# Sixteen token groups and eight expert blocks sent with a later landing awaited between GpSimd's dispatches

## The chip, the cores and the metric

The kernel runs on 1 core of one Trainium2 chip. The metric is the time of one execution on the device, in microseconds (us). Before the change it is 459.59 us, the median of 3 runs (458.38 to 463.1).

## What is computed

8192 tokens (128 graphs of 64 nodes, 128 features) go through a layer norm and a graph attention, and then through a layer norm and a mixture of 8 experts of which each token uses 2. Cut to what matters:

```python
def _L0_ffn_ref(x, Wg, bg, W1, b1, W2, b2):
    gate_scores = jnp.einsum('bsd,ed->bse', x, Wg) + bg
    topk_scores, topk_idx = jax.lax.top_k(gate_scores, K)        # K = 2 of E = 8
    topk_probs = jax.nn.softmax(topk_scores, axis=-1)
    combine = jnp.sum(topk_probs[..., None] * jax.nn.one_hot(topk_idx, E), axis=-2)
    for e in range(E):
        h = jax.nn.relu(jnp.einsum('bsd,hd->bsh', x, W1[e]) + b1[e])   # H = 512
        y = jnp.einsum('bsh,dh->bsd', h, W2[e]) + b2[e]
        out = out + combine[..., e:e + 1] * y
...
x = x + _L0_gnn_ref(_layernorm(x), adj, L0_gnn_W, L0_gnn_a)   # attention over 64 nodes, then elu
x = x + _L0_ffn_ref(_layernorm(x), ...)
```

All values are 32-bit floats, and so is the output.

## The kernel before

The tokens are worked in 16 groups of 512 (`GROUP`, 4 tiles of 128, `SUB`). The **token stage** is a software pipeline over these groups (`by_steps`): attention on TensorE, ScalarE and VectorE, the second norm (`xn2`), the gate, the choice of two experts, and for each token two slot numbers in a table in HBM, `expert_slots`, which has a region for each expert.

GpSimd writes the rows into that table. For each group its `step` (L503) waits for the slot numbers (`slot_ok`) and for the rows (`rowx_ok`), and issues eight indirect DMAs at L514, four tiles for the first choice and four for the second; each writes 128 rows of 130 floats to the places that 128 numbers name. They count up two semaphores, `rows_out[q][0]` and `rows_out[q][1]`: the first three and the other five, by `PARTS` (L49). Before the fifth dispatch GpSimd waits for the first semaphore (L513). `q` is the group's parity: there are two buffers of rows and of slot numbers. They are used again only when both semaphores of the group two before are full; this is waited for by SyncE's copy of `xn2` into the rows (`pass_on`, L427 to L440), and by VectorE before it writes the weights (`first_weight`, L999, the reciprocal at L1005) and the slot numbers (`write_slots`, L869). `rows_sent` (L344) is the wait for both semaphores.

In the **expert stage** blocks of 512 rows of one expert are loaded from `expert_slots` and run through the two matmul layers, each in three passes of high and low halves (L1425 to L1441). There are 36 blocks here. The first eight (two for each of the experts 0 to 3, `SURE_BLOCKS`) need only the first 11 groups, so TensorE starts on them while the last groups still pass through the token stage (`drain`); the others need all rows. The result of a block is turned round on TensorE (`transpose_y`), and VectorE multiplies it with the token's weight into one of four buffers (`weigh`, L1123; the multiplication is L1130). Before it takes a buffer again it waits until the four sends of the block before in that buffer have landed (`scattered[b]`, L1129). `weigh` of a block stands in VectorE's program ahead of the casts of the block after next (`halve`, first cast of a block at L1139), which TensorE needs for its second layer; TensorE's `transpose_y` of the next block needs the `weigh` too.

GpSimd sends each weighed block to `moe_rows` in HBM with four indirect DMAs (`send_rows`, L521, issued at L530). All of GpSimd's work is in one order: 16 groups of L514, then the sends of block 0, 1, 2 and so on. The sends of 28 blocks stand in a loop of `QUADS` = 7 turns of four blocks (L540 to L542), the others in the two loops behind it. In the end SyncE reads `moe_rows` back in two planes, the sums are made on VectorE, TensorE and GpSimd, and ScalarE's queue writes the output.

Of the kernel before, what the change touches and what calls it, by code (L numbers as in the profile page):

```python
# [19 lines left out]
SUB = 4  # L20
GROUP = SUB * P
GROUPS = TOKENS // GROUP
# [9 lines left out]
FULL = TOKENS // GROUP  # L32
BUFS = 4
QUADS = 7
POOL_SUMS = 4
PE_SUMS = 7
PE_FIRST = 4
# [8 lines left out]
META = 4  # L46
LOADS = 4
LEAD = 2
PARTS = (3, 2 * SUB - 3)  # L49
FIRST = 1  # L50
HIGH, LOW = 14, 15

# [25 lines left out]
def gnn_moe_kernel(nc, x, adj, w, wt, a, wg_t, bg, w1_t, b1_t, w2_t, b2_t, consts, out):  # L78
    ctx = ExitStack()
    with ctx:  # L80
# [3 lines left out]
        def sem(name):  # L84
            return ctx.enter_context(nc.semaphore(name))
# [116 lines left out]
        def moe_in(k, g):  # L202
            free = E if k == 0 else E - 1
            home = ((w1_raw, w2_raw), (w1_hi, w1_lo, w2_hi))[k][g // free][:, g % free]
            return home.bitcast(F32) if len(home.shape) == 2 else home.bitcast(F32).rearrange("p c d -> p (c d)")
# [129 lines left out]
        scattered = [sem(f"scattered{b}") for b in range(BUFS)]  # L335
# [8 lines left out]
        def rows_sent(eng, q, n):  # L344

            for half in range(2):
                eng.wait_ge(rows_out[q][half], 16 * PARTS[half] * n)

# [7 lines left out]
        def by_steps(eng, step, end=GROUPS + STAGES - 1):  # L356

            def at(t):  # L360
                step(t, [t - n if 0 <= t - n < GROUPS else None for n in range(STAGES)], t % 2, t // 2)

            for t in range(end):
                at(t)
# [5 lines left out]
        def pairs_and_rest(eng):  # L370

            eng.wait_ge(pairs_ok, 1)
            return [eng.value_load(until_i[0:1, E + n:E + n + 1], min_val=1, max_val=most) for n, most in ((0, 2 * E), (1, 2))]

        def all_sent(eng, pairs, rest):

            for b in range(2):
                eng.wait_ge(scattered[b], pairs * (16 * SUB) + 16 * SUB * QUADS)
            eng.wait_ge(scattered[2], rest * (16 * SUB) + 16 * SUB * QUADS)
            eng.wait_ge(scattered[3], 16 * SUB * (QUADS + 1))  # L380

# [7 lines left out]
        def sure_row(i):  # L389

            return i // 2 * CAP + i % 2 * GROUP
# [9 lines left out]
        def _(sp):  # L401
# [25 lines left out]
            def pass_on(m, q):  # L427

                g = 2 * m + q
                xn2_due, sent0, sent1, passed = [v if isinstance(v, int) else nc.snap(v) for v in  # L430
                                                 (SUB * g + SUB, 16 * PARTS[0] * m, 16 * PARTS[1] * m, 32 * g)]

# [54 lines left out]
        @block.gpsimd  # L487
        def _(pool):
            nc.gpsimd.memset(adj_i[:, :], 0).then_inc(int_zeros, 1)
            nc.gpsimd.memset(pad_rows[:, :, :, :], 0.0).then_inc(row_zeros, 1)  # L490
            pool.wait_ge(c_cst, 16)
            pool.wait_ge(row_zeros, 1)
            nc.gpsimd.tensor_copy(pad_rows[:, 0, :, ID].bitcast(I32), cst[:, C_PAD:C_FULL]).then_inc(pads_ok, 1)
            nc.gpsimd.tensor_scalar(pad_rows[:, 1, :, ID].bitcast(I32), cst[:, C_PAD:C_FULL], float(GROUP), None, ALU.add).then_inc(pads_ok, 1)
            pool.wait_ge(pads_ok, 2)
            for n in range(LOADS):
                pool.wait_ge(x_in[n], 16 * (GROUPS // LOADS))
            for i in range(SURE_BLOCKS):
                nc.gpsimd.dma_start(slots[sure_row(i):sure_row(i) + GROUP, :].rearrange("(p s) r -> p s r", s=SUB),
                                    pad_rows[:, i // 2 % 2, :, :]).then_inc(sure_out, 16)  # L500
            pool.wait_ge(sure_out, 16 * SURE_BLOCKS)

            def step(t, groups, q, m):  # L503
                gr = groups[4]
                if gr is not None:

                    pool.wait_ge(slot_ok, gr + 1)
                    pool.wait_ge(rowx_ok, 32 * (gr + 1))
                    pool.sem_inc(stood, 1)
                    for k in range(2):  # L510
                        for j in range(SUB):
                            if k * SUB + j == SUB:
                                pool.wait_ge(rows_out[q][0], 16 * PARTS[0] * (gr // 2 + 1))  # L513
                            nc.gpsimd.indirect_dma_start(  # L514
                                out=slots, out_offset=bass.IndirectOffsetOnAxis(
                                    ap=slot_i[q][:, k * SUB + j:k * SUB + j + 1], axis=0),
                                in_=rows[q][:, k, j, :], in_offset=None).then_inc(rows_out[q][k * SUB + j >= PARTS[0]], 16)

            by_steps(pool, step)

            def send_rows(i, b, landings=()):  # L521

                pool.wait_ge(ys_ok, i + (FIRST + 2))
                pool.sem_inc(stood, 1)
                for t in range(SUB):
                    if t == SUB // 2 and landings:
                        for of, sent in landings:
                            pool.wait_ge(scattered[of], sent * (16 * SUB))
                        pool.sem_inc(landed, 1)
                    nc.gpsimd.indirect_dma_start(  # L530
                        out=moe_rows, out_offset=bass.IndirectOffsetOnAxis(ap=ysi[b][:, t:t + 1], axis=0),
                        in_=ys[b][:, t, :], in_offset=None).then_inc(scattered[b], 16)

            def pool_sum(g):

                pool.wait_ge(moe_got[g], 16)
                x2 = x_all[:, g, :, :].rearrange("p s d -> p (s d)")
                nc.gpsimd.tensor_tensor(x2, x2, moe_in(0, g), ALU.add).then_inc(pool_sum_ok, 1)

            with pool.Fori(0, QUADS) as m:  # L540
                for b in range(BUFS):
                    send_rows(BUFS * m + b, b)  # L542
            for b in range(BUFS - 1):
                pool.wait_ge(scattered[b], QUADS * (16 * SUB))
            pool.sem_inc(landed, BUFS * QUADS - 1)
            pairs, rest = pairs_and_rest(pool)
            with pool.Fori(0, pairs) as n:

                send_rows(2 * n + BUFS * QUADS, 0, ((3, QUADS), (1, n + QUADS)))
                send_rows(2 * n + (BUFS * QUADS + 1), 1, ((0, n + (QUADS + 1)),))  # L550
            with pool.Fori(0, rest) as r:
                send_rows(2 * pairs + r + BUFS * QUADS, 2, ((1, pairs + QUADS), (2, r + QUADS)))
            send_rows(2 * pairs + rest + BUFS * QUADS, 3)
            pool.wait_ge(scattered[2], (rest + QUADS) * (16 * SUB))
            pool.sem_inc(landed, 1)
            pool_sum(GROUPS - POOL_SUMS)
            pool.wait_ge(scattered[3], (QUADS + 1) * (16 * SUB))
            pool.sem_inc(landed, 1)
            for g in range(GROUPS - POOL_SUMS + 1, GROUPS):
                pool_sum(g)  # L560
# [228 lines left out]
        def _(dve):  # L789
# [333 lines left out]
            def weigh(i, b, sent):  # L1123

                kept = (i + META) & (META - 1)
                dve.wait_ge(meta_ok, i + FIRST + 1)
                dve.wait_ge(yt_ps, i + 2)
                if later(sent):
                    dve.wait_ge(scattered[b], sent * (16 * SUB))  # L1129
                nc.vector.tensor_tensor(ys[b][:, :, :], tiles(ps_yt), meta[:, bass.ds(kept, 1), :, 0].rearrange("p n t -> p (n t)")  # L1130
                                        [:, :, None].to_broadcast([P, SUB, D]), ALU.mult)
                nc.vector.tensor_copy(ysi[b][:, :], meta[:, bass.ds(kept, 1), :, 1].rearrange("p n t -> p (n t)").bitcast(I32)
                                      ).then_inc(ys_ok, 1)
# [128 lines left out]
            def low_sum(g):  # L1262

                dve.wait_ge(moe_got[g], 16)
                x2 = x_all[:, g, :, :].rearrange("p s d -> p (s d)")
                nc.vector.tensor_tensor(x2, x2, moe_in(0, g), ALU.add).then_inc(sum_ok, 1)
# [3 lines left out]
            weigh(2 * pairs + rest + BUFS * QUADS, 3, QUADS)  # L1270
            for g in range(PE_FIRST + PE_SUMS, GROUPS - POOL_SUMS):
                low_sum(g)
            for g in range(GROUPS):
# [3 lines left out]
                if g in pe_groups:  # L1277
                    dve.wait_ge(pe_sum_ok, g - PE_FIRST + 1)
                    low = sum_banks[g - PE_FIRST][:, :]
                elif g >= GROUPS - POOL_SUMS:  # L1280
                    dve.wait_ge(pool_sum_ok, g - (GROUPS - POOL_SUMS) + 1)
                else:
                    dve.wait_ge(sum_ok, GROUPS - POOL_SUMS - PE_SUMS)
                nc.vector.tensor_tensor(x2, low, moe_in(1, g), ALU.add).then_inc(final_ok, 1)
# [258 lines left out]
```

## Time and profile before

| | |
|---|---|
| median of 3 runs | 459.59 us (458.38 to 463.1) |
| the profiled execution | 460.2 us |
| its span, first to last instruction | 458.4 us |
| mean granted TensorE clock | 0.963 |
| busy: TensorE (PE), VectorE (DVE), ScalarE (ACT), GpSimd (POOL) | 413.9, 358.8, 320.2, 288.8 us |
| dispatches L514 | 128, 127.7 us busy, 68.8 us idle just before them |
| sends L530 | 144 (40, 40, 32 and 32 by buffer) |

Times within the span are counted from its start. In a timeline a row has start, duration, engine, line, operation, output and inputs; the square bracket is the time in which the engine did nothing just before, and what ended it ("issue": nothing that the profile shows). "DMA to landing" counts from the start of the instruction that issues a DMA until its semaphore is full; it is given only where the records of a DMA are complete. The granted clock is 1.00 at 2.4 GHz and 0.50 at 1.2 GHz.

### The profile page before, as it was taken

The page shows a single profiled execution, that of the slowest core. Times are in us where ns is not written, and L with a number is a line of the kernel's source. Part 1 is how long each engine was busy: PE and PEld are TensorE (multiplying, and loading weights), DVE is VectorE, ACT ScalarE, POOL GpSimd, SP SyncE. Part 2 cuts the span into 40 slices and gives each one's busy share as a digit, 9 for nine tenths or more (in the row PEclk, how much of TensorE's full clock was granted, in tenths as well). Part 3 has the DMA queues.
Part 4 walks back from the last instruction along what each step waited for, and adds up shares of the span by engine and source line. Part 5 has one row for each costly group of instructions (what it writes and reads, how often), then busy time and mean ns, then how long its engine had stood idle before and what let it go on. Part 6 is the DMA issues. An engine that isn't in the chain of part 4 may idle for free.

```text
span 458.4 us, 9053 instructions
## 1 busy us (share of the span) xinstructions
PE 413.9 (90%) x2231; PEld 312.0 (68%) x2246; DVE 358.8 (78%) x1410; ACT 320.2 (70%) x760; POOL 288.8 (63%) x292
## 2 busy tenths in 40 slices
PE   7878988998888887899999999999999999999960
PEld 3646666666566655688878877877887878888620
DVE  6589999998698768779968867876886777777934
ACT  2578788888678886659987776786777768777400
POOL 1032776676676676677777777776675656566771
PEclk9899999999989996789999999999999999999995
DMA  6995332332253225443433333333322332287699
GB/s 174 278 387 196 107 102 84 96 104 80 64 144 94 85 83 140 119 135 102 140 110 93 98 99 117 95 93 106 92 87 82 93 111 77 67 270 235 233 319 313
DMA packets 56291, 63.03 MB, mean 137 GB/s; under 512 B 7744, under 2 KB 40896, under 8 KB 56000
## 3 DMA queue, kind: packets, MB, share of 16 engines
q1 hardware_dynamic: 35728, 33.28, 24.3%
q0 software_dynamic: 9344, 20.10, 13.1%
q10 hardware_dynamic: 11184, 9.26, 6.6%
q8 instruction: 12, 0.20, 0.2%
q14 instruction: 23, 0.19, 0.1%
HBM read 27.28 MB, written 26.94 MB: 118 GB/s over the span
## 4 chain that ended last, share of the span: by engine, by line
PE 51%; POOL 16%; issue 10%; DMA 8%; DVE 8%; ACT 3%; SPq 2%; ACTq 1%; POOLq 0%; DVEq 0%
POOL expert_slots L514 16%; PE bank L1441 7%; PE bank L1425 7%; PE bank L1439 7%; PE bank L1438 7%; PE bank L1429 7%; PE bank L1426 7%; DMA expert_slots<-rows,slot_i 4%; PE bank L1409 3%; PE bank L1417 3%; DMA moe_rows<-u,ysi 2%; DMA rows<-xn 1%; DMA w_hi<-moe_rows 1%; DVE hl L1146 1%; SPq L474 1%
## 5 line engine op out<-in xcount | busy, mean ns | idle before, releaser
L514 POOL DMA_INDIRECT expert_slots<-rows,slot_i x128 | 127.7, 998 | 68.8 <-issue 33.5
L1438 PE MATMUL bank<-hh,w_hi 128*128 128x512 f32 x144 | 61.0, 423 | 0.0
L1425 PE MATMUL bank<-xh,w_hi 128*128 128x512 f32 x144 | 59.5, 413 | 0.8 <-ACT xh L690 0.8
L705 ACT ACTIVATE yb<-bank,b_sb 128x512 f32<-128x512 f32 x36 | 24.8, 689 | 50.0 <-PE bank L1441 50.0
L1429 PE MATMUL bank<-xl,w_hi 128*128 128x512 f32 x144 | 57.7, 400 | 1.0 <-DVE xl L1115 1.0
L1441 PE MATMUL bank<-hl,w_hi 128*128 128x512 f32 x144 | 58.0, 403 | 0.2
L1439 PE MATMUL bank<-hh,w_lo 128*128 128x512 f32 x144 | 57.8, 401 | 0.0
L1426 PE MATMUL bank<-xh,w_lo 128*128 128x512 f32 x144 | 57.6, 400 | 0.0
L530 POOL DMA_INDIRECT moe_rows<-hrelu,ysi x40 | 41.7, 1041 | 19.0 <-issue 12.1
L530 POOL DMA_INDIRECT moe_rows<-hexp,ysi x40 | 40.5, 1012 | 18.2 <-issue 11.5
L1139 DVE CAST hh<-z 128x512 fp32r<-128x512 f32 x36 | 16.6, 462 | 44.2 <-ACT z L695 43.8
L699 ACT ACTIVATE hh<-bank,b_sb 128x512 fp32r<-128x512 f32 x72 | 50.0, 695 | 0.0
L530 POOL DMA_INDIRECT moe_rows<-u,ysi x32 | 33.6, 1051 | 17.0 <-issue 8.2
L530 POOL DMA_INDIRECT moe_rows<-xn,ysi x32 | 34.0, 1064 | 13.1 <-issue 10.0
L1307 PE MATMUL bank<-mask_b,ident_b 128*128 128x512 bf16 x146 | 36.4, 378 | 0.7
L1425 PEld LDWEIGHTS bank<-xh,w_hi 128*128 128x128 f32 x144 | 27.7, 192 | 10.8 <-issue 5.0
L1441 PEld LDWEIGHTS bank<-hl,w_hi 128*128 128x128 f32 x144 | 27.3, 190 | 10.8 <-DVE hl L1146 4.2
L1429 PEld LDWEIGHTS bank<-xl,w_hi 128*128 128x128 f32 x144 | 27.4, 191 | 8.2 <-DVE xl L1115 1.8
L695 ACT ACTIVATE z<-bank,b_sb 128x512 f32<-128x512 f32 x36 | 24.8, 688 | 10.5 <-PE bank L1429 9.5
L1426 PEld LDWEIGHTS bank<-xh,w_lo 128*128 128x128 f32 x144 | 27.7, 193 | 5.8
L1438 PEld LDWEIGHTS bank<-hh,w_hi 128*128 128x128 f32 x144 | 27.5, 191 | 5.4 <-DVE hh L1139 1.2
L1439 PEld LDWEIGHTS bank<-hh,w_lo 128*128 128x128 f32 x144 | 27.5, 191 | 4.3
(166 smaller groups left out, 1052.3 us busy)
## 6 DMA issues: line engine op xcount, KB each, us to landing
rows<-xn SPq DMA_DIRECT2D x32, 256.0 KB
xs<-expert_slots SPq DMA_DIRECT2D x27, 260.0 KB, 2.7
x_all<-x SPq DMA_DIRECT2D x16, 256.0 KB, 3.7
w_raw<-w_t SPq DMA_DIRECT2D x2, 2048.0 KB, 13.9
w_raw<-moe_rows SPq DMA_DIRECT2D x16, 256.0 KB, 4.1
out<-x_all ACTq DMA_DIRECT2D x16, 256.0 KB, 5.2
xs<-expert_slots ACTq DMA_DIRECT2D x11, 260.0 KB, 3.1
w_hi<-moe_rows SPq DMA_DIRECT2D x9, 256.0 KB, 4.2
```

The costliest lines, as they stand in the source:

```text
L514: nc.gpsimd.indirect_dma_start(out=slots, out_offset=bass.IndirectOffsetOnAxis(ap=slot_i[q][:, k * SUB + j:k * SUB + j + 1], axis=0), in_= ...
L530: nc.gpsimd.indirect_dma_start(out=moe_rows, out_offset=bass.IndirectOffsetOnAxis(ap=ysi[b][:, t:t + 1], axis=0), in_=ys[b][:, t, :], in_o ...
L695: nc.scalar.activation(hr[c], ps_h[c][:, :], ACT.Relu, bias=b1_sb[:, e, c:c + 1]).then_inc(r_ok, 1)
L699: nc.scalar.activation(hh[:, c, :], ps_h[c][:, :], ACT.Relu, bias=b1_sb[:, e, c:c + 1]).then_inc(hh_odd_ok, 1)
L705: nc.scalar.activation(yb[:, :], ps_y[:, :], ACT.Identity, bias=b2_sb[:, e:e + 1]).then_inc(yb_ok, 1)
L1307: nc.tensor.matmul(tiles(tile), ident_b[:, :], mask_b[:, :, :], start=True, stop=True)
L1425: nc.tensor.matmul(ps_h[c][:, :], w1_hi[:, e, chunk], xh[:, :], start=True, stop=False)
L1426: nc.tensor.matmul(ps_h[c][:, :], w1_lo[:, e, chunk], xh[:, :], start=False, stop=False)
L1429: nc.tensor.matmul(ps_h[c][:, :], w1_hi[:, e, chunk], xl[:, :], start=False, stop=True).then_inc(h_ps, 1)
L1438: nc.tensor.matmul(ps_y[:, :], w2_hi[:, e, c, :], hh[:, c, :], start=c == 0, stop=False)
L1439: nc.tensor.matmul(ps_y[:, :], w2_lo[:, e, c, :], hh[:, c, :], start=False, stop=False)
L1441: last = nc.tensor.matmul(ps_y[:, :], w2_hi[:, e, c, :], hl[:, c, :], start=False, stop=c == HC - 1)
```

## The change

`PARTS` becomes 4 and 4, so the semaphore that is awaited before a group's fifth dispatch counts four dispatches and no longer three. After the last group GpSimd waits until all rows have landed. The sends of the first eight blocks (`CALM`) come out of the loop, and each but the first waits until the four sends of the block ahead of it have landed. The loop begins at its third turn. Nothing else is changed.

```diff
+CALM = 2 * BUFS
...
-PARTS = (3, 2 * SUB - 3)
+PARTS = (SUB, SUB)
...
-            with pool.Fori(0, QUADS) as m:
+            for q in range(2):
+                rows_sent(pool, q, GROUPS // 2)
+            for i in range(CALM):
+                if i > 0:
+                    pool.wait_ge(scattered[(i - 1) % BUFS], 16 * SUB * ((i - 1) // BUFS + 1))
+                send_rows(i, i % BUFS)
+            with pool.Fori(CALM // BUFS, QUADS) as m:
                 for b in range(BUFS):
                     send_rows(BUFS * m + b, b)
```

## Rows read from the trace of the kernel before

**Rows 1.** Chain that ended last: shares by engine; pieces: start us, us, what

```profile
PE 51%; POOL 16%; issue 10%; DMA 8%; DVE 8%; ACT 3%; SPq 2%; ACTq 1%; POOLq 0%; DVEq 0%
...
55.67 2.96 DMA expert_slots<-rows,slot_i
58.63 0.27 issue
```

**Rows 2.** Stretches: length, busy PE, PEld, DVE, ACT, POOL (x instructions), clock, DMA, GB/s

```profile
53.00:178.00 125.00, 108.88 (x746) 79.50 (x756) 107.22 (x681) 98.81 (x328) 87.18 (x89) 0.98 0.33 97
...
226.00:280.00 54.00, 53.91 (x260) 42.54 (x260) 41.60 (x84) 41.39 (x71) 41.99 (x40) 1.00 0.34 103
```

**Rows 3.** Waits: who waited for what: total us, times, longest us

```profile
POOL expert_slots L514 <- issue: 33.5, 110, 0.3
POOL expert_slots L514 <- DMA expert_slots<-rows,slot_i: 19.7, 15, 2.2
...
DVE rows L1005 <- DMA expert_slots<-rows,slot_i: 11.6, 6, 3.4
```

**Rows 4.** Timeline of GpSimd: groups 1, 5 and 15, last dispatch, sends

```profile
56.98 0.96 POOL L514 DMA_INDIRECT expert_slots<-rows,slot_i  x1 [0.30 <-issue]
58.90 0.95 POOL L514 DMA_INDIRECT expert_slots<-rows,slot_i  x1 [0.96 <-DMA expert_slots<-rows,slot_i]
...
102.30 1.47 POOL L514 DMA_INDIRECT expert_slots<-rows,slot_i  x1 [0.30 <-issue]
105.64 0.95 POOL L514 DMA_INDIRECT expert_slots<-rows,slot_i  x1 [1.87 <-DMA expert_slots<-rows,slot_i]
...
216.84 0.96 POOL L514 DMA_INDIRECT expert_slots<-rows,slot_i  x1 [0.30 <-issue]
218.44 1.16 POOL L514 DMA_INDIRECT expert_slots<-rows,slot_i  x1 [0.65 <-DVE ysi L1132]
...
222.69 1.44 POOL L514 DMA_INDIRECT expert_slots<-rows,slot_i  x1 [0.30 <-issue]
224.43 0.96 POOL L530 DMA_INDIRECT moe_rows<-hrelu,ysi  x1 [0.30 <-issue]
...
228.41 0.95 POOL L530 DMA_INDIRECT moe_rows<-hrelu,ysi  x1 [0.30 <-issue]
...
267.47 1.48 POOL L530 DMA_INDIRECT moe_rows<-hrelu,ysi  x1 [0.31 <-issue]
```

**Rows 5.** Landings, source view of L514: all; dispatches 56.98, 102.30, 216.84, 222.69

```profile
DMA to landing us min/median/max: 2.3/2.4/4.3
...
DMA to landing us min/median/max: 2.3/2.3/2.3
...
DMA to landing us min/median/max: 3.3/3.3/3.3
...
DMA to landing us min/median/max: 2.4/2.4/2.4
...
DMA to landing us min/median/max: 3.0/3.0/3.0
```

**Rows 6.** Timeline of VectorE: block 4 weighed, first casts of blocks 6 and 13

```profile
232.63 0.69 DVE L1130 TENSOR_TENSOR hrelu<-bank,meta 128x512 f32<-128x512 f32 x1 [2.27 <-DMA moe_rows<-hrelu,ysi]
...
233.53 0.43 DVE L1139 CAST hh<-z 128x512 fp32r<-128x512 f32 x1
...
280.48 0.43 DVE L1139 CAST hh<-z 128x512 fp32r<-128x512 f32 x1 [1.44 <-ACT z L695]
```

**Rows 7.** Timeline of SyncE's queue: the copies of rows before group 5's dispatches

```profile
99.67 1.28 SPq L440 DMA_DIRECT2D rows<-xn  x2
```

**Rows 8.** Source view of L530 from 224 to 267 us: landings of sends

```profile
DMA to landing us min/median/max: 2.2/2.4/3.3
```

**Rows 9.** Stretches of 2 us, columns as in rows 2

```profile
189.00:191.00 2.00, 0.93 (x11) 0.68 (x11) 1.86 (x13) 1.61 (x3) 1.44 (x2) 1.00 0.48 112
...
197.00:199.00 2.00, 2.00 (x6) 1.52 (x6) 1.38 (x14) 0.69 (x1) 1.57 (x2) 0.50 0.15 50
```

## The prediction

> **What bounds the kernel now.** I read the chain of waits first. TensorE carries about half of it and GpSimd a sixth [rows 1]; a share that large for an engine that does little but issue DMAs means a stretch that GpSimd sets alone. The table of stretches shows where: between 53 and 178 us GpSimd is busy for 87.18 of 125 us, and that is more than it looks, because each dispatch has some 0.30 us before it in which nothing is waited for [rows 2, 4]. The list of waits settles it. After the first dispatch GpSimd stands before a dispatch of L514 only for its own 0.3 us (110 times) or for the landing of its own third dispatch (15 times, 19.7 us); it hardly ever waits for rows or slots. VectorE on the other hand waits 6 times, 11.6 us in all, at L1005 for a group's dispatches to land, before it may write the next rows [rows 3]. So from group 1 on the token stage walks at GpSimd's pace: 14 groups from the fifth dispatch of group 1 (58.90) to that of group 15 (218.44) take 159.54 us, 11.40 each [rows 4].
>
> From there GpSimd goes straight on with the results of the expert blocks: its first send starts at 224.43, while TensorE is already blocks ahead. Four buffers hold the results, and VectorE's weighing of block 4 has to wait 2.27 us for block 0's last send to land [rows 6]. From 226 to 280 us TensorE is busy for 53.91 of 54 us [rows 2]: here it is the bound, but with almost nothing in hand against GpSimd. GpSimd is therefore late already where it hands over, and what is added to it up to there comes out at the end.
>
> **The change, part 1: the wait before the fifth dispatch.** Nothing is added but time: the fifth waits for the fourth's landing and no longer for the third's. The consumers of a group (SyncE's copies, VectorE's L1005 and slots) wait for both halves, eight dispatches in sum, so the new split costs them nothing. What stands behind the wait on GpSimd is the fifth to eighth dispatch and every later group; for these wait VectorE, and SyncE's copy of the rows of the group after next.
>
> Price of one group: start of the fourth + its time to landing + 0.27 us until the next dispatch starts, less the start of the fifth as it was. (The 0.27: in the chain a landing at 55.67 + 2.96 = 58.63 stands that far ahead of the next dispatch [rows 1].) The source view, narrowed to one dispatch, gives a landing for the eight odd groups. Group 1: 56.98 + 2.3 + 0.27 - 58.90 = 0.65. Group 15: 216.84 + 2.4 + 0.27 - 218.44 = 1.07 [rows 4, 5]. All eight in order: 0.65, 0.26, 0.23, 2.16, 0.18, 1.88, 2.36, 1.07, together 8.8. The even groups have no landing in that view. I bound them by nothing and by the odd groups' 8.8 and take the half, 4.4. Sum: 13.2 us over the stage; up to group 12 it is 5.4 + 7/8 of 4.4 = 9.2.
>
> Bounds: with every fourth landing after the shortest time of any dispatch of L514, 2.3 [rows 5], the odd groups give 0.65, 0.26, 0, 1.26, 0, 0.38, 0.76, 0.97 = 4.3, the even ones nothing: 4.3. If the fourth takes each time as long as the third did, the fifth moves by a whole stride, 1.26 (0.96 + 0.30) in 16 groups: 20.2.
>
> Why the small values are likely often: in group 5 the fifth started at 105.64, so the third had landed at 105.37; the fourth, issued 1.26 later than the third, landed at 102.30 + 3.3 = 105.6 [rows 4, 5]. Both had been held by something, and that was over. SyncE had issued two copies of rows from 99.67 on [rows 7]. The Trainium skill, "DMA: Bandwidth & Descriptors", Queues, rings and completion order, says that each DMA engine takes turns between the queues that have work, so a copy stretches a dispatch that runs beside it; the rows agree, and by that rule alone a group of this kind would cost 0.23 and sixteen of them 3.7, not 13.2. Groups 7, 11 and 13 cost 2.16, 1.88 and 2.36, whatever the reason, so I stay with the sum over the rows. The same page, Anatomy of one DMA — SWDGE (gpsimd) path, speaks against the change: it puts the fixed cost of a GpSimd DMA at about 2.0 us plus bytes/436e3, most of it the wait for the write's receipt; for a dispatch's 128 rows of 520 B that is an estimate of 2.15, close to the 2.3 here, and whoever waits for a landing pays it.
>
> **Part 2: before the first send.** GpSimd now waits until all rows have landed. The last dispatch started at 222.69 and took 3.0 to land, and the first send started 1.74 later [rows 4, 5]. Now it starts at 222.69 + 13.2 + 3.0 + 0.27 = 239.2, 14.7 later. With a landing of 2.3 it is 14.0.
>
> **Part 3: the first eight blocks.** Before, 32 sends took 267.47 - 224.43 = 43.04 us, 1.345 each, 5.38 a block [rows 4]. Now a block costs three strides (4.03), the landing of its fourth send and 0.27. Nearest rows for that landing: 2.2 to 3.3, median 2.4, among the sends of these blocks [rows 8]; block 0's own last send (228.41, VectorE freed at 232.63) took 3.95 [rows 4, 6]. With 2.4 a block costs 6.7. Taking them out of the loop adds and removes no DMA; that costs nothing.
>
> Does it reach TensorE? VectorE's casts for blocks 6 and 13 start at 233.53 and 280.48: 6.71 a block [rows 6]. GpSimd's 6.7 is the same pace, so the waits alone, without part 1, would leave the kernel nearly where it is; after block 7 the loop sends again at 5.38 and falls behind no further. But with part 1 ahead of it, the whole train comes 14.7 later:
>
> - weighing of block 4: 239.2 + 4.03 + 2.4 (or 3.95) + 0.27 = 245.9 (or 247.4), instead of 232.63: 13.3 (14.8) later. VectorE and TensorE themselves come only 9.2 later, from the token stage, so they stand still here for some 4 to 5 us.
> - weighing of block 11: 239.2 + 8 x 6.7 = 292.8; the cast follows 0.9 later as at 232.63 and 233.53: 293.7 instead of 280.48, 13.2 later.
>
> Then comes TensorE's clock. Where TensorE stood for part of the time from 189 to 193 us (0.93 of 2 us busy), its granted clock was 0.50, that is 1.2 GHz, in the three rows from 193 to 199, of which the last stands here [rows 9]. A stand of 4 to 5 us is longer, so I expect such a fall; six to seven us at the half cost 3 to 3.5, of which little is covered, because GpSimd's pace leaves TensorE no gaps. Bounds: nothing and 3.5. With the stall's 13.3 to 14.8 the delay is 13.3 to 18.3; I take 15.4, below the middle, since 14.8 rests on one send. After block 13 TensorE sets the pace as before, and the tail (last sends, planes read, sums) hangs on it: 0.
>
> Sum: the profiled execution took 460.2; 460.2 + 15.4 = 475.6. The median of the runs, 459.59, is 0.6 lower: 475.0.
>
> **The rivals.**
>
> *Larger.* The fourth dispatch is held as long as the third was, and the sends land in 3.3: first send at 222.69 + 20.2 + 3.27 = 246.2, block 11 weighed at 246.2 + 8 x 7.6 = 307.0, cast at 307.9, 27.4 later: 487. For it: groups 7, 11, 13. Against it: groups 3, 5, 9, where the fourth landed 0.2 after the third.
>
> *Not slower.* Dispatches are slow because others are in flight; a queue that is emptied in mid-group brings every dispatch to 0.96 + 0.30 and every landing to 2.3. Then a group takes 7 x 1.26 + 2.3 + 0.27 = 11.39, just the 11.40 of now; the first send starts at 225.3, a block takes 3.78 + 2.2 + 0.27 = 6.25, block 11 is weighed at 275.3, before anyone needs it: 460. The point from which it decides is the fourth's landing: it must be at 2.3 in every group, the collided ones too. The Trainium skill has in the same page, Latency and other measured facts, that a lighter HBM load makes the fixed cost smaller, which would work this way. Against it: fourth dispatches took up to 3.3 with a copy beside them [rows 5, 7], and the change removes no copy.
>
> *The wait is hidden.* If the token stage were bound by VectorE, part 1 would cost nothing and the time would be 462, from part 2 alone. Against it stand the 110 dispatches that followed at once, and the 11.6 us that VectorE waited [rows 3].
>
> **How the numbers follow.** About 1% (4.6 us) is what a measurement of this kernel can tell from no change. Forecast (delay 9 to 20, 469 to 480): 0.72. Larger (480 to 490): 0.14. Smaller than forecast but over 1% (464 to 469): 0.04. Not slower, or hidden (within 1%): 0.07. Faster by over 1%, if the emptied queue did more than that rival says: 0.03. Faster 0.03, same 0.07, slower 0.90. A range from 466 to 485 leaves out less than 2 in 10.
>
> **What would show it.** GpSimd's list of waits: the wait of L514 for its own DMA grows from 19.7 to about 33 us. The first send starts near 239. L530 gets seven new waits for its own landings, about 2 us each. VectorE's wait at L1130 grows from 2.3 to 6 to 8 us, most of it at block 4, and TensorE's clock shows 0.5 shortly after. The stretch from block 14 to the end is as long as now. I am wrong if L514's wait grows by less than 5 us, or if it grows as said and VectorE's casts from block 6 on are less than 9 us late.

## The result

The changed kernel takes 479.5 us (median of 10 runs, 475.54 to 482.08) beside 462.65 us for the kernel before on the same chips (10 runs): 1.0365 times as long, 95% interval 1.0319 to 1.041, or about 17 us. Its profiled execution took 477.1 us with a span of 475.3, against 460.2 and 458.4. In the changed file the dispatches of a group are L515 (L514 before), the sends L531 (L530), VectorE's weighing L1137 (L1130) and the first cast L1146 (L1139). One run of a later experiment (482.42 us, the landing wait moved) lay over 1.5% above the fastest of its kernel and is left out of its ratio.

The chain that ended last has changed sides: GpSimd carries a third of it, twice its share in [rows 1].

```profile
POOL 33%; PE 26%; issue 20%; DMA 10%; DVE 4%; ACT 3%; SPq 2%; ACTq 1%; POOLq 0%; DVEq 0%
```

The list of waits (total us, times, longest) shows what GpSimd and VectorE stood for. The rows for L515 and L1012 answer to [rows 3].

```profile
POOL expert_slots L515 <- issue: 33.8, 111, 0.3
POOL expert_slots L515 <- DMA expert_slots<-rows,slot_i: 29.6, 16, 3.1
...
DVE rows L1012 <- DMA expert_slots<-rows,slot_i: 19.6, 10, 3.1
...
POOL moe_rows L531 <- DMA moe_rows<-hexp,ysi: 5.3, 3, 2.1
POOL moe_rows L531 <- DMA moe_rows<-u,ysi: 4.9, 3, 2.1
...
DVE hrelu L1137 <- DMA moe_rows<-hrelu,ysi: 6.9, 3, 4.7
DVE hexp L1137 <- DMA moe_rows<-hexp,ysi: 6.6, 3, 2.9
DVE u L1137 <- DMA moe_rows<-u,ysi: 4.0, 2, 2.3
DVE xn L1137 <- DMA moe_rows<-xn,ysi: 3.8, 2, 2.0
```

GpSimd waits 29.6 us for its own dispatches instead of 19.7, and VectorE 19.6 instead of 11.6 for a group to land. VectorE's wait before it weighs a block was one of 2.3 us; now there are ten, 21.3 us together.

GpSimd's timeline: the fifth dispatch of groups 1 and 15, the last dispatch, the first sends of blocks 0, 1, 2 and 7. It answers to [rows 4].

```profile
60.51 0.95 POOL L515 DMA_INDIRECT expert_slots<-rows,slot_i  x1 [1.60 <-DMA expert_slots<-rows,slot_i]
...
229.66 0.96 POOL L515 DMA_INDIRECT expert_slots<-rows,slot_i  x1 [1.60 <-DMA expert_slots<-rows,slot_i]
...
233.50 0.96 POOL L515 DMA_INDIRECT expert_slots<-rows,slot_i  x1 [0.30 <-issue]
236.91 0.96 POOL L531 DMA_INDIRECT moe_rows<-hrelu,ysi  x1 [2.45 <-DMA expert_slots<-rows,slot_i]
...
243.72 0.95 POOL L531 DMA_INDIRECT moe_rows<-hexp,ysi  x1 [2.07 <-DVE ysi L1139]
...
251.44 0.96 POOL L531 DMA_INDIRECT moe_rows<-u,ysi  x1 [2.08 <-DMA moe_rows<-hexp,ysi]
...
288.02 0.96 POOL L531 DMA_INDIRECT moe_rows<-xn,ysi  x1 [2.08 <-DMA moe_rows<-u,ysi]
```

A group now costs (229.66 - 60.51) / 14 = 12.08 us instead of 11.40. The last dispatch starts 10.8 later, the first send 12.5 later, and from block 0 to block 7 a block costs (288.02 - 236.91) / 7 = 7.30. The bracket of block 1's first send names VectorE's weighing of block 4 (`ysi`); block 0's last landing had released both.

VectorE: block 4 weighed, first casts of blocks 6 and 13, in answer to [rows 6].

```profile
242.94 0.69 DVE L1137 TENSOR_TENSOR hrelu<-bank,meta 128x512 f32<-128x512 f32 x1 [4.71 <-DMA moe_rows<-hrelu,ysi]
...
243.84 0.43 DVE L1146 CAST hh<-z 128x512 fp32r<-128x512 f32 x1
...
296.15 0.42 DVE L1146 CAST hh<-z 128x512 fp32r<-128x512 f32 x1
```

The delay is 10.3 us at block 6 and 15.7 at block 13; at the end of the span it is 16.9. So most of it is there when GpSimd begins to send, and some 5 us grow while it sends the first eight blocks.

### The profile page after: what moved, and what is told of

It reads as the page before. It is cut to its first block, busy times and chain, and to the rows that moved or that the text cites. A ratio compares the mean times of both kernels' runs of the same rounds, so it can differ in the third digit from the quotient of the medians.

```text
span 475.3 us, 9043 instructions
## 1 busy us (share of the span) xinstructions
PE 419.2 (88%) x2231; PEld 311.2 (65%) x2246; DVE 358.9 (76%) x1410; ACT 321.5 (68%) x760; POOL 290.6 (61%) x292
## 4 chain that ended last, share of the span: by engine, by line
POOL 33%; PE 26%; issue 20%; DMA 10%; DVE 4%; ACT 3%; SPq 2%; ACTq 1%; POOLq 0%; DVEq 0%
POOL expert_slots L515 26%; POOL moe_rows L531 7%; PE bank L1448 4%; PE bank L1432 3%; PE bank L1446 3%; PE bank L1445 3%; PE bank L1436 3%; PE bank L1433 3%; DMA moe_rows<-hexp,ysi 2%; DMA expert_slots<-rows,slot_i 2%; DMA rows<-xn 2%; PE bank L1416 1%; PE bank L1424 1%; DVE hl L1153 1%; DMA w_hi<-moe_rows 1%
## 5 line engine op out<-in xcount | busy, mean ns | idle before, releaser
L515 POOL DMA_INDIRECT expert_slots<-rows,slot_i x128 | 128.6, 1005 | 77.7 <-issue 33.8
L531 POOL DMA_INDIRECT moe_rows<-hrelu,ysi x40 | 42.4, 1059 | 22.4 <-issue 11.5
L531 POOL DMA_INDIRECT moe_rows<-hexp,ysi x40 | 43.6, 1091 | 18.1 <-issue 10.1
L531 POOL DMA_INDIRECT moe_rows<-u,ysi x32 | 33.1, 1036 | 16.9 <-issue 7.9
L1146 DVE CAST hh<-z 128x512 fp32r<-128x512 f32 x36 | 16.2, 450 | 33.5 <-ACT z L702 32.5
L531 POOL DMA_INDIRECT moe_rows<-xn,ysi x32 | 31.5, 984 | 14.2 <-issue 8.8
L1432 PEld LDWEIGHTS bank<-xh,w_hi 128*128 128x128 f32 x144 | 27.6, 192 | 13.3 <-issue 7.6
## 6 DMA issues: line engine op xcount, KB each, us to landing
w_raw<-w_t SPq DMA_DIRECT2D x2, 2048.0 KB, 13.2
```

Of the source, the lines that this page charges most:

```text
L515: nc.gpsimd.indirect_dma_start(out=slots, out_offset=bass.IndirectOffsetOnAxis(ap=slot_i[q][:, k * SUB + j:k * SUB + j + 1], axis=0), in_= ...
L531: nc.gpsimd.indirect_dma_start(out=moe_rows, out_offset=bass.IndirectOffsetOnAxis(ap=ysi[b][:, t:t + 1], axis=0), in_=ys[b][:, t, :], in_o ...
L1432: nc.tensor.matmul(ps_h[c][:, :], w1_hi[:, e, chunk], xh[:, :], start=True, stop=False)
```

## The experiments

Each ratio is that of a kernel to the kernel before, timed on the same chip. Two theories stand against each other. A: the token stage carries the loss, because GpSimd sets its pace, and the waits between blocks add what GpSimd is slower than TensorE's 6.7 us a block. B: the waits between the blocks carry it, and the late hand-over is taken up by the buffers.

### The parts alone

Only the split of the eight dispatches:

```diff
-PARTS = (3, 2 * SUB - 3)
+PARTS = (SUB, SUB)
```

> Only the first part: the fifth dispatch of a group waits for the fourth (4 and 4), the sends stay in the loop without waits. Theory A, the token stage carries the loss: GpSimd's wait of L514 for its own DMA grows from 19.7 to about 30 us, the first send starts near 235 instead of 224.4, the first cast of block 6 comes about 11 us later, and after that GpSimd sends at 5.4 us a block and nothing is added: about 11 us slower than before. Rival B, the waits between the blocks carry it: the late hand-over is taken up by the four buffers and the time stays within 1% of before.

Measured: 474.93 against 461.5 us, 1.028 (1.0237 to 1.0322), 12.9 us slower. GpSimd's timeline and the first casts of blocks 6 and 13:

```profile
237.69 0.96 POOL L514 DMA_INDIRECT expert_slots<-rows,slot_i  x1 [0.30 <-issue]
238.95 0.96 POOL L530 DMA_INDIRECT moe_rows<-hrelu,ysi  x1 [0.30 <-issue]
...
247.60 0.43 DVE L1139 CAST hh<-z 128x512 fp32r<-128x512 f32 x1
...
295.30 0.43 DVE L1139 CAST hh<-z 128x512 fp32r<-128x512 f32 x1 [1.42 <-ACT z L695]
```

Block 6 comes 14.1 us late and block 13 14.8: nearly all of the loss is there at the hand-over, and hardly anything is added. B falls. The expected first send was 235; this execution began 4 us later than that. GpSimd's timeline shows where these came from. The start of a group's fifth dispatch, less 0.27 and less the start of the awaited dispatch, is how long the awaited one took to land. The awaited fourths took 2.94 us on average here and 2.64 in the changed kernel, which makes 0.30 x 16 = 4.8 us; seven groups of sixteen had 3 us or more here, one there.

Only the other two parts, with `PARTS` as before:

```diff
+            for q in range(2):
+                rows_sent(pool, q, GROUPS // 2)
+            for i in range(CALM):
+                if i > 0:
+                    pool.wait_ge(scattered[(i - 1) % BUFS], 16 * SUB * ((i - 1) // BUFS + 1))
+                send_rows(i, i % BUFS)
+            with pool.Fori(CALM // BUFS, QUADS) as m:
```

> Only the second and third part: the wait for all rows before the first send and the landing waits of blocks 1 to 7; the fifth dispatch waits for the third as before. Theory A with the 0.8 us from a landing to the next block's first send that the changed kernel shows: first send at 226, 7.3 us a block, the first cast of block 13 at 285 instead of 280.5, about 5 us slower. By the prediction's 0.27 us instead: 6.7 a block, 0 to 1.5 us slower. Rival B: 12 us slower or more.

Measured: 469.49 against 461.5 us, 1.0164 (1.0127 to 1.0201), 7.5 us slower. That is more than the 5 expected, and far from the 0 to 1.5 that follows from the prediction's 0.27. First sends of blocks 0 and 7, and the first casts of blocks 6 and 13:

```profile
228.75 1.16 POOL L531 DMA_INDIRECT moe_rows<-hrelu,ysi  x1 [2.29 <-DMA expert_slots<-rows,slot_i]
...
281.09 0.96 POOL L531 DMA_INDIRECT moe_rows<-xn,ysi  x1 [2.07 <-DMA moe_rows<-u,ysi]
...
236.36 0.43 DVE L1146 CAST hh<-z 128x512 fp32r<-128x512 f32 x1
...
289.75 0.42 DVE L1146 CAST hh<-z 128x512 fp32r<-128x512 f32 x1
```

A block costs (281.09 - 228.75) / 7 = 7.48. Block 6 is 2.8 late and block 13 9.3: 6.4 us grow over seven blocks, 0.9 each, where 7.48 - 6.71 = 0.77 was to be expected.

Only the wait for all rows before the first send:

```diff
+            for q in range(2):
+                rows_sent(pool, q, GROUPS // 2)
             with pool.Fori(0, QUADS) as m:
```

> The kernel before with the second part alone: GpSimd waits until all rows have landed before block 0's first send, no landing waits between blocks. By both theories small: the first send about 2 us later, block 4 weighed 2 us later, and the buffers taken up after that: 0 to 2 us slower.

Measured: 464.16 against 462.99 us, 1.0015 (0.9977 to 1.0054). It cannot be told from nothing, as expected.

### The 0.8 us between a landing and the next block

The chain of the changed kernel shows what one landing wait consists of (start, duration, what):

```profile
248.40 2.24 DMA moe_rows<-hexp,ysi
250.63 0.02 issue
250.66 0.04 POOLq L525
250.70 0.74 issue
251.44 0.96 POOL moe_rows L531
```

The data has landed at 250.63, but the next send starts 0.8 us later; 0.74 of it pass after the count at L525 (`sem_inc(stood)`), which stands, with the wait for the weighed rows, between the landing wait and the first send. The wait before a group's fifth dispatch stands directly ahead of it, and there it is 0.27 [rows 1]. In the experiment it is moved there for the blocks too:

```diff
-                if i > 0:
-                    pool.wait_ge(scattered[(i - 1) % BUFS], 16 * SUB * ((i - 1) // BUFS + 1))
-                send_rows(i, i % BUFS)
+                send_rows(i, i % BUFS, ahead=i > 0)
...
                 pool.sem_inc(stood, 1)
+                if ahead:
+                    pool.wait_ge(scattered[(i - 1) % BUFS], 16 * SUB * ((i - 1) // BUFS + 1))
                 for t in range(SUB):
```

> The whole change, but the landing wait of blocks 1 to 7 stands behind the wait for the weighed rows and the count that goes with it, directly ahead of the block's first send. If the 0.8 us from landing to send is work of GpSimd's queue that the early wait lays bare (0.74 us of it after the count), it falls to about 0.3, a block costs 6.8 instead of 7.3, and the kernel is 3 to 4 us faster than the changed one, 13 us slower than before. If the landing itself or the start of a send after an idle time is slow, it stays 17 us slower than before.

Measured: 474.85 against 461.5 us, 1.0289 (1.0231 to 1.0348), 13.3 us slower than before and so 3.6 less than the changed kernel (the two intervals leave 0.2 to 7). First sends of blocks 0 and 7; then, from the chain, the last send of block 3, and from the timeline the first of block 4:

```profile
235.43 0.95 POOL L533 DMA_INDIRECT moe_rows<-hrelu,ysi  x1 [2.42 <-DMA expert_slots<-rows,slot_i]
...
282.81 0.95 POOL L533 DMA_INDIRECT moe_rows<-xn,ysi  x1 [1.91 <-DMA moe_rows<-u,ysi]
...
260.00 2.70 DMA moe_rows<-xn,ysi
...
262.97 0.95 POOL L533 DMA_INDIRECT moe_rows<-hrelu,ysi  x1 [1.53 <-DMA moe_rows<-xn,ysi]
```

The landing at 260.00 + 2.70 = 262.70 is followed by the send 0.27 later, and a block costs (282.81 - 235.43) / 7 = 6.77. Only the place of the wait was changed, so the half microsecond a block comes from there. It is not the start alone, though. The start after a landing fell by 0.53. From the fourth send's start to the next block's first send it is 2.81 us on average over seven blocks, 3.09 in the changed kernel: half of what the start gave went into longer landings. From a block's first send to its fourth it is 3.96 instead of 4.21, which gives the other half. Why landings and strides changed was not tried, nor which of the two instructions between wait and send costs the 0.5 us.

The same place of the wait with `PARTS` = (3, 5), so that the token stage is that of before:

> The second and third part as in e2_calm, but with the landing wait directly ahead of the first send as in e4_late_wait. Theory: GpSimd's pace decides against TensorE's 6.7 us a block. With 6.8 instead of 7.3 to 7.5 us a block the loss that grows from block to block is gone: the first cast of block 13 at about 283.5, 3 to 4 us slower than before, 3.5 faster than e2_calm. If the wait itself costs whatever its place: as e2_calm, 7.5 us slower than before.

Measured: 465.29 against 462.99 us, 1.0067 (1.0025 to 1.011), 3.1 us slower, against 7.5 with the wait in front. First sends of blocks 0 and 7, first casts of blocks 6 and 13:

```profile
227.29 1.00 POOL L533 DMA_INDIRECT moe_rows<-hrelu,ysi  x1 [2.46 <-DMA expert_slots<-rows,slot_i]
...
275.00 0.96 POOL L533 DMA_INDIRECT moe_rows<-xn,ysi  x1 [2.71 <-DMA moe_rows<-u,ysi]
...
234.76 0.53 DVE L1146 CAST hh<-z 128x512 fp32r<-128x512 f32 x1
...
284.00 0.42 DVE L1146 CAST hh<-z 128x512 fp32r<-128x512 f32 x1
```

A block costs (275.00 - 227.29) / 7 = 6.82 instead of 7.48, and from block 6 to block 13 the delay grows from 1.2 to 3.5 us, by 2.3 instead of 6.4. So 4.4 (2 to 7, by the intervals) of the 7.5 us that parts 2 and 3 cost came from the place of the wait, as GpSimd went from just slower than TensorE to nearly level with it.

### The wait before the fifth dispatch, taken away and eased

Without it:

```diff
-                            if k * SUB + j == SUB:
-                                pool.wait_ge(rows_out[q][0], 16 * PARTS[0] * (gr // 2 + 1))
```

> The kernel before without any wait ahead of the fifth dispatch (the consumers wait for both halves as before). Theory A: a group costs GpSimd 8 dispatches of 1.27, 10.2 us instead of 11.4, unless VectorE's own 10.2 to 10.4 a step takes over; the first send comes some 14 us earlier and the kernel is 10 to 15 us faster than before. If the wait were hidden: the same time. If more dispatches in flight slow each other down (landings well over 2.4, dispatches over 1.0): less than 5 us faster, or slower.

Measured: 453.15 against 461.5 us, 0.9802 (0.9763 to 0.9842), 8.4 us by the medians and 9.1 by the ratio; a little under the 10 to 15 expected. For the second's landing instead of the third's:

```diff
-PARTS = (3, 2 * SUB - 3)
+PARTS = (2, 2 * SUB - 2)
```

> The kernel before with the fifth dispatch waiting for the second's landing (2 and 6). Theory: the price of the wait is the landing of the awaited dispatch less the moment at which the fifth could go anyway (1.27 after the fourth). The second has landed by then in most groups, and the longest landing of 4.3 leaves 0.8: L514 waits for its own DMA for under 6 us, and the time is within 3 us of the kernel without the wait, 6 to 9 faster than before. If the wait's mere presence costs (the queue emptied in mid-group): as before.

Measured: 452.29 against 462.99 us, 0.9791 (0.9737 to 0.9845), 9.7 us faster. The source views of the dispatches (mean and count, first and last start) and the waits, first without the wait, then with the second's:

```profile
L512 POOL DMA_INDIRECT expert_slots<-rows,slot_i x128: 954/958/1789, 43.4 to 210.6; - x128
DMA to landing us min/median/max: 2.3/2.4/3.6
...
POOL expert_slots L512 <- issue: 36.6, 120, 0.3
```

```profile
L514 POOL DMA_INDIRECT expert_slots<-rows,slot_i x128: 952/958/1475, 42.0 to 207.6; - x128
...
POOL expert_slots L514 <- DMA expert_slots<-rows,slot_i: 1.1, 1, 1.1
```

Without any wait a dispatch still has a median of 958 ns and lands after 2.4 us, the medians of before: no sign that more dispatches in flight hold each other up. GpSimd still follows one dispatch with the next 120 times, so it stays saturated, at (210.6 - 43.4) / 127 x 8 = 10.5 us a group, and VectorE has no wait left for its landings. The last dispatch is 12 to 15 us earlier, the kernel only 9 to 10. The rest is lost ahead of the expert blocks: the first cast of block 0 starts at 185.59 before and at 177.98 and 177.55 here, only 7.6 and 8.0 us earlier. What holds VectorE and TensorE there was not tried. Both versions beat both kernels.

### What makes the third dispatch late

```diff
-                for k in range(2):
-                    sp.dma_start(rows[q][:, k, :, 0:D], xn2[q][:, :, :]).then_inc(rowx_ok, 16)
+                sp.dma_start(rows[q][:, 0, :, 0:D], xn2[q][:, :, :]).then_inc(rowx_ok, 16)
+                if later(m):
+                    sp.dma_start(rows[q][:, 1, 0:1, 0:D], xn2[q][:, 0:1, :]).then_inc(rowx_ok, 16)
...
```

> The kernel before with SyncE's second copy of a group's rows cut from four tiles to one, from group 2 on: the second choices of three tiles in four carry old features, all waits and dispatches are as before. If the copies beside them make the second and third dispatch land late (3 to 4.3 us), the third lands at 2.3 to 3, L514's wait for its own DMA falls from about 20 to under 13 us, and the time falls by 4 to 7 us. If the late landings come from the dispatches' own queue: no change in either.

Measured: 457.9 against 462.99 us, 0.9889 (0.9855 to 0.9923), 5.1 us faster.

```profile
POOL expert_slots L517 <- DMA expert_slots<-rows,slot_i: 9.9, 14, 2.2
```

The wait for the third falls from 19.7 to 9.9 us, with all dispatches as before. By the timeline the awaited third takes 2.93 us to land on average instead of 3.33, and 3 us or more in four groups of sixteen instead of ten; the expected 2.3 to 3 was not reached in all. So the second copy alone was behind half of what GpSimd waited for. The first copy stayed as it was, and by what way a copy holds up a dispatch was not tried.

### The landing waits with an early hand-over

The whole change, but with the second's landing (2 and 6):

> The whole change but with the fifth dispatch waiting for the second's landing (2 and 6): GpSimd hands over early and then sends the first eight blocks with the landing waits. Theory: the waits between blocks cost only what GpSimd is behind. It starts to send near 211, block 0 has landed by 218, 4 us before block 4 is weighed (222), and the 7.4 us a block against TensorE's 6.7 eat this up by about block 10: 0 to 3 us slower than e5_second, 7 to 10 faster than before. If the landing waits cost a fixed sum whatever the start, as e2_calm's 7.5 over before: 7 to 8 slower than e5_second, 2 faster than before.

Measured: 455.19 against 462.96 us, 0.9843 (0.9797 to 0.989). Against the version with the second's landing alone (0.9791) that is 2.4 us more (give or take 3, by the intervals), where the same waits cost 7.5 (give or take 2) on the kernel before. First casts of blocks 6 and 13, here and then in that version:

```profile
224.54 0.43 DVE L1146 CAST hh<-z 128x512 fp32r<-128x512 f32 x1 [1.35 <-ACT z L702]
...
275.44 0.42 DVE L1146 CAST hh<-z 128x512 fp32r<-128x512 f32 x1
```

```profile
224.65 0.43 DVE L1139 CAST hh<-z 128x512 fp32r<-128x512 f32 x1 [1.42 <-ACT z L695]
...
272.33 0.43 DVE L1139 CAST hh<-z 128x512 fp32r<-128x512 f32 x1 [1.49 <-ACT z L695]
```

At block 6 nothing is lost, at block 13 3.1 us: the lead of the early hand-over pays for the first slow blocks.

## Why the prediction was right or wrong

**The bound: right.** The token stage walks at GpSimd's pace, and its lateness at the hand-over comes out at the end. With the wait changed alone the kernel is 12.9 us slower, without the wait 9.1 faster. The rival "the wait is hidden" (462) and the rival "not slower" (460) are gone; for the second the landings did get nearer to the shortest time, but not near enough. The awaited fourths landed after 2.64 us on average, where that rival needs 2.3 in every group. The awaited thirds of the kernel before had taken 3.33, and a fourth starts 1.26 later: 1.26 + 2.64 - 3.33 = 0.57 us a group stay.

**Part 1: the working held, the size lay within the scatter.** 13.2 us were put down, 10.8 came in the profiled execution. One execution is a weak witness here. The last dispatch started at 222.7, 225.5, 225.7 and 223.9 in the four executions with the third's landing (before, the second and third part alone, the rows alone, the late wait with 3 and 5), and at 233.5, 237.7 and 232.1 with the fourth's (the changed kernel, the first part alone, the late wait): on average 10.0 apart, 6.4 to 15.0 by pairs. The three groups whose fourth landed 3.2 to 3.9 us after its start carried 6.4 of the 8.8 in the sum. How many such landings come differs from one execution to the next: of the sixteen awaited fourths one took over 3 us in the changed kernel, seven in the first part alone, one with the late wait. The one is group 5's, 109.49 - 0.27 - 105.46 = 3.76, which the view of landings does not give:

```profile
105.46 0.96 POOL L515 DMA_INDIRECT expert_slots<-rows,slot_i  x1 [0.30 <-issue]
109.49 0.96 POOL L515 DMA_INDIRECT expert_slots<-rows,slot_i  x1 [3.07 <-DMA expert_slots<-rows,slot_i]
```

That the copies beside the dispatches make landings late is borne out, since cutting one of them halves the wait for the third. The price of 3.7 us that the prediction set beside its sum on that ground is far below the 10.8.

**Part 2: right in the sum, by luck.** 3.41 us passed from the last dispatch to the first send (233.50 to 236.91) instead of 3.27. But the landing took 2.44 instead of 3.0, and 0.97 instead of 0.27 passed until the send: the error of part 3 is here too, covered by a shorter landing. By itself this part costs nothing that can be measured.

**Part 3: the term that was mis-sized.** 6.7 us a block were 4.03 for three strides, 2.4 for the landing and 0.27 until the next send. Measured were 4.21, 2.29 and 0.80 on average, together 7.30. The 0.27 is the step that failed: the price of a wait directly ahead of a dispatch was carried over to one with another wait and a count behind it. Level with TensorE's 6.71 at 6.7, GpSimd is slower at 7.3. The sentence that the waits alone would leave the kernel nearly where it is was wrong: 7.5 us.

**The clock: wrong in the profiled execution.** A fall to 1.2 GHz was expected when TensorE stands for 4 to 5 us before block 6. The stand was shorter: the first cast of block 5 came 7.8 us late, not 9.2, and that of block 6 10.3, not 13.3 to 14.8, and TensorE stood for 1.8 of the 4 us from 241 to 245. The fall did not come. With the first part alone TensorE stood for 3.0 of 4 us, and it did. Stretches of 2 us (busy PE, PEld, DVE, ACT, POOL, granted clock, DMA share, GB/s), first the changed kernel, then the first part alone, then the row of the kernel before that lies between those of [rows 9]:

```profile
241.00:243.00 2.00, 1.09 (x7) 0.69 (x5) 0.06 (x1) 2.00 (x4) 0.65 (x1) 1.00 0.19 60
243.00:245.00 2.00, 1.15 (x6) 0.72 (x6) 1.87 (x6) 1.81 (x4) 0.97 (x2) 1.00 0.00 0
245.00:247.00 2.00, 2.00 (x8) 1.26 (x8) 1.97 (x4) 0.00 (x0) 1.70 (x2) 1.00 0.61 168
```

```profile
244.00:246.00 2.00, 0.60 (x5) 0.36 (x3) 0.00 (x0) 2.00 (x5) 1.69 (x2) 1.00 0.73 255
246.00:248.00 2.00, 0.39 (x3) 0.42 (x4) 1.23 (x4) 1.32 (x3) 1.39 (x3) 0.96 0.11 33
248.00:250.00 2.00, 2.00 (x7) 1.58 (x6) 1.97 (x6) 0.00 (x0) 1.70 (x2) 0.50 0.44 57
```

```profile
191.00:193.00 2.00, 1.32 (x5) 0.46 (x3) 1.26 (x9) 1.65 (x4) 1.65 (x2) 0.84 0.34 121
```

After two stretches with 1.09 and 1.15 of 2 us busy the clock stayed at 2.4 GHz; after 0.60 and 0.39 it fell, and in the kernel before it fell after 0.93 and 1.32 too. The changed kernel's profiled execution had the highest mean clock of all its executions on record (0.962; the others 0.944 to 0.959), so a fall in the others is not ruled out.

**The sum was near by luck: its errors cancel.** At block 6 the delay was 10.3 instead of 13.3 to 14.8; then it grew where no growth was foreseen, to 15.7 at block 13 instead of 13.2; and a last 1.2 us came in behind it. 475.0 were named, 479.5 measured, inside the range. Against the 459.59 from which it started that is 15.4 foreseen; against the 462.65 measured beside it, 16.9 came.

**What would show it.** L514's wait for its own DMA was to grow to 33 (29.6, and 33.8 with the first part alone), the first send to start near 239 (236.9), seven sends to wait about 2 us for the block ahead (they do). VectorE's wait was to be 6 to 8 us, most at block 4; it was 21.3 with 4.7 at block 4. That row gives the error in part 3 away. TensorE's clock was to show 0.5 shortly after; it did not.

**Open.** The first part alone (12.9) and the two others alone (7.5) make 20.4, together they make 16.9. The intervals reach some 2 us each way, and the token stage's end scatters by 3 to 6 us between executions of the same code, so the runs do not decide whether the parts overlap. In the profiled executions the last dispatch of the first part alone started 4.2 us later than the changed kernel's (237.7 and 233.5) by the same code, which is more than the gap of 3.5.

## What to carry to other kernels

A wait is priced at the engine that has no slack: here the 0.7 us that each of 16 groups lost came out at the end, and the same landing waits cost 7.5 us behind a late engine and 2.4 (give or take 3) behind an early one. When two engines run level, half a microsecond per turn decides, so here the wait belonged directly ahead of the instruction that needs it, behind everything that can be done beforehand. And a price read at one wait was not the price of another that other instructions follow.

## What the runs showed of the hardware

The start of a send after a landing depended on what lay between wait and send: 0.27 us where the wait was the last thing ahead, 0.8 us with another wait and one count in between, at landings of 2.2 to 2.7. More indirect dispatches in flight did not slow them: with no wait their median was 958 ns and the landing 2.4 us, as before. What made them land late was in good part SyncE's second copy of a group's rows; with it cut, the wait for the third was halved, 19.7 to 9.9 us.
